# Expert stage of a six-sublayer network: routing, zero columns, scatters and the rotary opening in another order

## The diff under test

All eight scatters of the first half are issued in the cross block. The zero columns of the rotary parts, filled by ScalarE as the expert block opens, are filled after tiles 6 and 8, one of q and k each; a small GELU takes their place at the opening. VectorE routes the second half ahead of the weight copies of steps 0 and 2 instead of behind them; TensorE makes logits and counts behind the `expert` of the same step. The second half is scattered behind three stores instead of four, and GpSimd's cosine step moves to the start of the block. The rotary opening (add, layer norm, projection of q and k) moves behind the last tile on all engines, and the projection of v of the first half moves from the rotary block to there, into bank 6.

```diff
-def narrow_prepare_scalar(act, k, n, s):
-    for which in "qk":
-        pad = n.parts[which][:, :, :, NSEG * HD:SEG]
...
+def narrow_prepare_scalar(act, k, n, s, which):
+    pad = n.parts[which][:, :, :, NSEG * HD:SEG]
...
@@ cross block, gpsimd
-            route_scatter_pool(pool, k, m, 0, range(SCATTERS_EARLY))
+            route_scatter_pool(pool, k, m, 0, range(CHOICES * HT))
...
-SCATTERS_EARLY = 7
-ROUTED_BY = 4
-HOME_AT = 22
-TURN_AT = 27
+ROUTED_BY = 3
+PADS_AT = (6, 8)
@@ expert block, gpsimd
-            route_scatter_pool(pool, k, m, 0, range(SCATTERS_EARLY, CHOICES * HT))
+            pool.wait_ge(hidden_ready, 1)
+            box_cosine_pool(pool, box, 0)
             for j in range(SLOT_TILES):
                 if j == ROUTED_BY:
                     route_wait_pool(pool, m, 1)
                     route_scatter_pool(pool, k, m, 1, range(CHOICES * HT))
-                    box_cosine_pool(pool, box, 0)
@@ expert block, vector
             for j in range(SLOT_TILES - WEIGHT_RING):
-                copy_weights(dve, m, j + WEIGHT_RING)
+                if j not in (LOGITS_AFTER - 1, COUNTS_AFTER - 1):
+                    copy_weights(dve, m, j + WEIGHT_RING)
                 if j == LOGITS_AFTER - 1:
                     dve.wait_ge(m.logits_then_counts, 1)
                     step(route_logits_vector(dve, k, m, ROUTE_BANK))
                     for c in range(CHOICES):
                         route_pick_vector(dve, k, m, 1, c)
+                    copy_weights(dve, m, j + WEIGHT_RING)
                 elif j == COUNTS_AFTER - 1:
                     dve.wait_ge(m.logits_then_counts, 2)
                     step(route_counts_vector(dve, k, m, ROUTE_BANK))
                     route_slots_vector(dve, k, m, 1)
+                    copy_weights(dve, m, j + WEIGHT_RING)
                     route_shares_vector(dve, k, m, 1)
...
-                elif j == HOME_AT:
-                    add_half(dve, k, turn, 0)
-                elif j == HOME_AT + 1:
-                    norm_stats(dve, k, rotary, 0)
-                elif j == HOME_AT + 2:
-                    norm_root(dve, k, rotary, 0)
-                elif j == HOME_AT + 3:
-                    norm_z_vector(dve, k, rotary, 0)
+            add_half(dve, k, turn, 0)
+            norm_vector_half(dve, k, rotary, 0)
             norm_zT_vector(dve, k, rotary, ROUTE_BANK)
@@ expert block, scalar
-            narrow_prepare_scalar(act, k, turned, rotary)
+            act.activation(h[:, 0, 0:E], k.w["gate"], ACT.Gelu_apprx_tanh)
...
-                elif j == TURN_AT - 1:
-                    norm_z_scalar(act, k, rotary, 0)
+                elif j in PADS_AT:
+                    narrow_prepare_scalar(act, k, turned, rotary, "qk"[PADS_AT.index(j)])
             weigh(SLOT_TILES - 1)
+            norm_z_scalar(act, k, rotary, 0)
@@ expert block, tensor
-                    elif j == LOGITS_AFTER:
-                        route_logits_tensor(pe, k, s, 1, ROUTE_BANK).then_inc(m.logits_then_counts, 1)
-                    elif j == COUNTS_AFTER:
-                        route_counts_tensor(pe, k, m, 1, ROUTE_BANK).then_inc(m.logits_then_counts, 1)
-                    elif j == TURN_AT:
-                        norm_tensor(pe, k, rotary, 0, ROUTE_BANK)
-                    elif j == TURN_AT + 1:
-                        wait_zT(pe, rotary, 0)
-                        project_half(pe, k, rotary, ROUTE_BANK, k.zT, k.w["wq1"], 0)
-                        project_half(pe, k, rotary, CHUNK_BANK, k.zT, k.w["wk1"], 0)
                 if j >= 1 and j != HALF_TILES:
                     expert(j - 1)
+                if j == LOGITS_AFTER:
+                    route_logits_tensor(pe, k, s, 1, ROUTE_BANK).then_inc(m.logits_then_counts, 1)
+                elif j == COUNTS_AFTER:
+                    route_counts_tensor(pe, k, m, 1, ROUTE_BANK).then_inc(m.logits_then_counts, 1)
+            norm_tensor(pe, k, rotary, 0, ROUTE_BANK)
+            wait_zT(pe, rotary, 0)
+            project_half(pe, k, rotary, ROUTE_BANK, k.zT, k.w["wq1"], 0)
+            project_half(pe, k, rotary, CHUNK_BANK, k.zT, k.w["wk1"], 0)
+            pe.wait_ge(weighted, SLOT_TILES - 2)
+            project_half(pe, k, rotary, VALUES_BANK, k.zT, k.w["wv1"], 0)
...
-VALUES_BANK = 7
+VALUES_BANK = OUT_BANKS[0]
@@ rotary block, tensor
-            project_half(pe, k, s, VALUES_BANK, k.zT, W["wv1"], 0)
```

More of the change, by code:

```diff
@@ L872, in narrow_prepare @@
     step(pool.memset(n.parts["k"][:, :, :, NSEG * HD:SEG], 0.0))
-def narrow_prepare_scalar(act, k, n, s):
-    for which in "qk":
-        pad = n.parts[which][:, :, :, NSEG * HD:SEG]
-        zero = k.minus[:, :, :].rearrange("p h (t c) -> p t h c", t=NT)
-        act.activation(pad, zero, ACT.Copy, scale=0.0).then_inc(s.prep, 1)
+def narrow_prepare_scalar(act, k, n, s, which):
+    pad = n.parts[which][:, :, :, NSEG * HD:SEG]
+    zero = k.minus[:, :, :].rearrange("p h (t c) -> p t h c", t=NT)
+    act.activation(pad, zero, ACT.Copy, scale=0.0).then_inc(s.prep, 1)
 def narrow_prepare_rest(pool, n, s):
```

## What the kernel has to compute

```python
x = x + cross_attention(_layernorm(x), ctx, ...)
# third: mixture of experts
gate_probs = jax.nn.softmax(jnp.einsum('bnd,de->bne', xn, gate_w), axis=-1)
top_k_probs, top_k_idx = jax.lax.top_k(gate_probs, 2)
top_k_weights = top_k_probs / jnp.sum(top_k_probs, axis=-1, keepdims=True)
comb = jnp.sum(jax.nn.one_hot(top_k_idx, E) * top_k_weights[..., None], axis=2)
h = jax.nn.gelu(jnp.einsum('bnd,edf->benf', xn, w1))
x = x + jnp.einsum('bne,bend->bnd', comb, jnp.einsum('benf,efd->bend', h, w2))
# fourth: attention with rotary positions
q, k, v = xn @ w_q.T, xn @ w_k.T, xn @ w_v.T
q, k = _apply_rope(q, cos, sin), _apply_rope(k, cos, sin)
x = x + softmax(q @ k.T / sqrt(8)) @ v @ w_o.T
```

## Where the time went without the edit

| what | value |
|---|---|
| median of three runs | 616.43 us |
| the profiled execution: its own time / its span | 614.33 us / 612.5 us |
| mean granted TensorE clock | 0.908 |
| TensorE matmul, busy | 496.5 us (81%) |
| VectorE, busy | 371.2 us (61%) |
| ScalarE, busy | 279.3 us (46%) |
| GpSimd, busy | 128.7 us (21%) |
| one expert tile in mid-stage, GELU (L1690) to GELU | 201.41 to 203.20: 1.79 us |
| weight copies, L1411 | 30 of 752 ns |

### One profiled run, no edit

The page is one execution under the profiler, slowest core; times in us unless marked ns, Lnnn a source line. Parts: engine busy times, 40 slices in busy tenths (PEclk is TensorE's granted clock), DMA queues, the critical chain, the costliest instruction groups (busy, mean ns, idle before and its releaser), DMA issues. The chain is left out here.

```text
span 612.5 us, 11628 instructions
## 1 busy us (share of the span) xinstructions
PE 496.5 (81%) x4634; PEld 351.5 (57%) x4637; DVE 371.2 (61%) x819; ACT 279.3 (46%) x395; POOL 128.7 (21%) x132
## 2 busy tenths in 40 slices
PE   4976576888469996536789888799999999999785
PEld 3754334544258996524355464685686568658553
DVE  5375796797626455487778458367536635762544
ACT  3464363667456463434567733462157135124012
POOL 2680000000404875400000027207203400000000
PEclk9997687899759998868699989899999999999797
DMA  9200000240020450292000011005301620460001
GB/s 297 101 0 1 1 1 1 85 193 2 32 70 29 106 200 32 65 229 65 1 2 3 1 42 28 1 3 148 59 1 77 73 22 2 103 63 7 1 1 35
DMA packets 29000, 33.38 MB, mean 55 GB/s; under 512 B 3412, under 2 KB 25588, under 8 KB 28628
## 3 DMA queue, kind: packets, MB, share of 16 engines
q1 hardware_dynamic: 27188, 28.62, 19.1%
q0 software_dynamic: 1472, 3.03, 1.4%
q10 hardware_dynamic: 288, 1.00, 0.5%
HBM read 24.19 MB, written 10.44 MB: 57 GB/s over the span
## 5 line engine op out<-in xcount | busy, mean ns | idle before, releaser
L2253 DVE SCALAR_TENSOR_TENSOR box_e<-ps,box_e 128x512 f32<-128x512 f32 x64 | 41.0, 684 | 45.0 <-PE ps L2120 45.0
L2202 ACT ACTIVATE box_e<-ps 128x1024 f32<-128x1024 f32 x32 | 32.8, 1024 | 60.7 <-PE ps L2104 60.3
L1062 ACT ACTIVATE cross_e<-ps 128x1024 f32<-128x1024 f32 x32 | 32.7, 1022 | 30.2 <-PE ps L986 30.1
L1411 DVE COPY tile_weights<-expert_weights 128x1024 f32 x30 | 22.5, 752 | 37.8 <-PE ps L1740 25.2
L1062 ACT ACTIVATE rotary_e<-ps 128x1024 f32<-128x1024 f32 x32 | 32.8, 1024 | 26.7 <-PE ps L986 26.2
L2238 DVE TENSOR_REDUCE box_top<-ps 128x4 f32<-128x1024 f32 x32 | 38.4, 1215 | 6.7 <-PE ps L2088 5.9
L1157 DVE TENSOR_REDUCE rotary_top<-ps 128x4 f32<-128x1024 f32 x32 | 37.8, 1218 | 5.7 <-PE ps L968 5.0
L1157 DVE TENSOR_REDUCE cross_top<-ps 128x8 f32<-128x1024 f32 x32 | 37.7, 1220 | 5.6 <-PE ps L968 5.1
L2188 ACT ACTIVATE box_factors<-ps 128x1024 f32<-128x1024 f32 x8 | 8.2, 1023 | 70.2 <-PE ps L2141 70.2
L2088 PE MATMUL ps<-box_k,box_q 64*128 64x256 f32 x256 | 35.5, 400 | 2.7 <-DVE box_top L2238 2.4
L2120 PE MATMUL ps<-box_sums,box_pairs 42*128 42x128 f32 x512 | 36.2, 283 | 0.9 <-DVE box_e L2253 0.9
(11 more groups left out here) (295 smaller groups left out, 1064.6 us busy)
## 6 DMA issues: line engine op xcount, KB each, us to landing
expert_weights<-in_experts SPq DMA_DIRECT2D x1, 4096.0 KB, 13.4
box_pairs<-pair_features SPq DMA_DIRECT2D x64, 64.0 KB
pair_features<-late_box_feat SPq DMA_DIRECT2D x3, 1024.0 KB
wide<-in_wide SPq DMA_DIRECT2D x4, 512.0 KB, 8.3
slots<-in_empty_slots SPq DMA_DIRECT2D x2, 975.0 KB, 12.0
late_box_rows<-in_box_rows SPq DMA_DIRECT2D x3, 512.0 KB, 5.2
box_pairs<-size_waves SPq DMA_DIRECT2D x16, 80.0 KB
pair_features<-early_box_feat SPq DMA_DIRECT2D x1, 1024.0 KB
```

Source lines behind the costliest of these rows:

```text
L1062: act.activation(n.e[:, r % 4, :, :].rearrange("p g c -> p (g c)"), k.ps[:, bank:bank + 2, :].rearrange("p a c -> p (a c)"), ACT.Exp, scal ...
L1411: dve.tensor_copy(m.w[j % WEIGHT_RING][:, :], m.experts[:, bass.ds(column, 2 * F)]).then_inc(m.w_copied, 1)
L2202: ins_ = act.activation(e[:, (KB * b + item[2]) % 3, 4 * item[3]:4 * item[3] + 4, :].rearrange("p (c a) q -> p a c q", a=2), k.ps[:, bank: ...
L2253: ins_ = dve.scalar_tensor_tensor(out=part, in0=k.ps[:, G_BANK + 2 * (n % 2) + r, :] .rearrange("p (h q) -> p h q", h=H), scalar=1e-6, in1 ...
```

## A guess before measuring

A chain through all engines (scatter and load back, thirty expert tiles on TensorE, rotary opening) was taken to set the end; -1.5 + 0.4 + 0.5 - 3 - 1 = -4.6 us gave 612.0 us, range 608.0 to 616.5.

## Measured

Change in run time: -1.1%.

The changed kernel takes 608.81 us (median of nine runs, 606.24 to 610.44) against 616.43 us; the ratio is 0.9889, 95% interval [0.986, 0.9918], so 6.8 us less by the ratio, by its interval 5.1 to 8.6. Its profiled execution has a span of 606.7 us and a mean granted clock of 0.905 (before: 612.5 us and 0.908).

What follows compares the result with a forecast made beforehand.

Steps and rivals of the forecast that it cites:

- The opening behind the last tile: End of the expert stage: with ScalarE free of tiles, the last split comes about 3 us earlier: -3.
- The values' projection out of the rotary block's start: Start of the rotary block: ScalarE waits there for the values' projection until 258.50; moving it away gives -1 us.
- The earlier scatter: Front of the expert block: eighth scatter put in the cross block, slots come about 1.5 us sooner: -1.5.
- The block boundary opens 1.3 us later: Expert block's start: the eighth scatter keeps the boundary open some 1.3 us longer, so the second half's layer norm starts later.
- ScalarE's zero columns cost nothing at the opening: Expert block's opening, kernel before: the zero columns, 3.71 us on ScalarE, cost nothing there.
- they cost about 0.4 us: Zero columns among the expert tiles: each piece of 1.85 us meets about 1.6 us of slack: +0.4.
- The order of routing and weight copies: Expert tiles: weight copies behind the picks and slots come later and may stall TensorE once: +0.5 us.

## Review

### Why the prediction was right in its direction and short in its size

The prediction named 612.0 us, range 608.0 to 616.5, from a sum of -4.6 us; measured are 608.81 us and -6.8 us by the ratio. The main cause of the measured gain is the back of the change (the rotary opening and, behind it, the values' projection, both moved behind the last expert tile), and foremost the opening. With the opening and the values' projection moved and nothing else, the kernel takes 610.28 us beside 613.36 us, 4.0 us less by the ratio; with the whole change but the opening left among the tiles it takes 611.75 us beside 613.98 us, and its ratio keeps only 1.8 us of the 6.8. By places in the timelines the opening is worth 2.8 to 3.2 us and the values' projection 1.7. No part but the opening shows in the time by itself: with the zero columns, the values' projection or the routing order alone put back the kernel took 607.37, 607.67 and 608.38 us, and with the eighth scatter alone put back 609.53 us, all within the noise of 608.81. Their terms below are differences between places in single traces, and the places of the whole change are counted from the last step of the first half's routing, ahead of everything that was changed. The half clock is TensorE's granted clock of 0.50 (1.2 GHz).

Rows of the kernel before that the readings below use: of TensorE, then VectorE and ScalarE at the split, then TensorE and VectorE at the start of the rotary block.

```profile
188.38 0.18 PE L1427 MATMUL ps<-picked,below 128*128 128x32 bf16 x1 [0.16 <-DVE moe_odds L1467]
...
193.53 1.16 PE L1740 MATMUL ps<-tile_weights,hidden 128*128 128x128 f32 x8 [1.20 <-ACT hidden L1690]
...
240.68 1.16 PE L221 MATMUL ps<-const,z 128*128 128x128 f32 x4 [4.77 <-DVE z L169]
241.63 1.91 PE L1740 MATMUL ps<-tile_weights,hidden 128*128 128x128 f32 x8
...
247.13 0.69 DVE L1789 TENSOR_TENSOR rotary_full<-z 128x512 f32<-128x512 f32 x1
...
250.54 2.94 ACT L919 ACTIVATE rotary_parts<-rotary_full 128x1536 bf16<-128x1536 f32 x3
...
256.41 2.05 PE L1257 MATMUL ps<-weights,zT 128*128 128x128 f32 x8 [6.18 <-PEq L1582]
...
258.26 3.40 PE L962 MATMUL ps<-identb,rotary_parts 128*128 128x128 bf16 x32
...
260.21 0.69 DVE L1153 COPY rotary_k<-ps 128x1024 bf16<-128x1024 bf16 x1 [4.12 <-PE ps L962]
```

**The opening behind the last tile, predicted -3: held.** From the GELU of tile 26 (of tiles 0 to 29) to the last bfloat16 split it is 21.24 us before and 18.42 after, and 21.60 when the opening alone goes back: 2.8 to 3.2 us. The way was as forecast: a rotation that starts about 1 us sooner, and a ScalarE that is then free of tiles. Among the tiles VectorE reached the normed rows by steps between weight copies; TensorE waited 4.8 us for them, and ran its next eight products at the half clock (1.91 us, 1.06 in mid-stage). With the opening behind the tiles the last expert result is weighed nine us sooner. Nearly all of that is spent on the serial opening, and the rotation starts only 0.9 us sooner behind that GELU (10.70 us in place of 11.59). What remains came from ScalarE: before, rotated q lay ready at 247.82 (247.13 + 0.69), but ScalarE weighed tiles until 250.64 and began to split at 250.54; now q is ready at 243.63 and the split begins at 243.67.

**The values' projection out of the rotary block's start, predicted -1: too small.** It is worth 1.7 us: from the last split to the first copy of k in the rotary block it is 4.81 us before, 3.07 after, 4.80 with the projection alone put back. The forecast priced ScalarE's wait for the values. What the copy of k waits for is TensorE: the eight products of that projection stand ahead of the transposes of q and k and run at the half clock (2.05 us), after 6.2 us without work in the kernel before.

**The earlier scatter, predicted -1.5: held, but it needs its companion.** The GELU of the first tile comes 1.76 us sooner, and 1.64 of that go when the eighth scatter alone goes back into the expert block. The block boundary opens 1.3 us later, as forecast (ScalarE's first operation behind it 11.96 us from the common row before, 13.24 after). That ScalarE's zero columns cost nothing at the opening was true of the kernel before only, whose rows came late: put back there beside the early scatter, they make TensorE wait 1.69 us for ScalarE, and the first GELU comes 1.1 us later. Among the tiles, where the change has them, they cost about 0.4 us, as predicted.

**The order of routing and weight copies, predicted to cost 0.5: the step that failed.** The prediction saw weight copies coming later, and not what the old order costs. With the old order alone put back, TensorE waits 1.29 us for VectorE's picks (the choice of experts), which stand behind a weight copy, and then 1.20 us for the GELU behind the routing's exponential; with the new order there is no wait for the picks, the other is 0.82 us, and no late weight copy stalls a tile. In the kernel before, the first of these waits was only 0.16 us, as TensorE had been at the half clock until shortly ahead of it, and the second 1.20 us. So the new order gains, by an estimate from these waits, about 0.5 us against the kernel before, where the clock rose late, and about 1.6 us where it rises early.

**TensorE's clock, left out of the sum: about -1.6 between these two traces.** It rose from 1.2 to 2.4 GHz 10.07 us behind the first GELU before and 6.63 after. In the changed kernel and in the one with only the opening put back, whose instructions are the same up to there, it rose at 6.63 and 4.49 us, and the first needed 1.02 us more from tile 0 to tile 14. At that rate the 3.44 us between before and after are an estimated 1.6 us; with 0.5 gained by the order and 0.4 lost to the zero columns that makes the measured difference from tile 0 to tile 14, 34.21 us before and 32.51 after. The Trainium skill, "TensorE: Matmul & The Clock Gate", section "What's actually happening", says that the number of slow products at the start differs between runs of the same kernel. The two traces with the same instructions agree, here in mid-kernel. In the two kernels with scatter, zero columns and order as before (the kernel before, and that with only the back of the change) it rose at 10.07 and 9.95 us, in the six others, with at least two of these three parts changed, between 4.49 and 6.80. So the early rise seems to come with the new front, yet no part of it, put back alone, brought the late rise back; which parts together make it was not tried, and stays open. GpSimd's two moves (the second half scattered one store sooner, the cosine step earlier) were not put back at all; from tile 14 to tile 15, where the second half's rows come in, it is 3.75 us both before and after.

**And back again.** At the first copy of k the changed kernel is 8.0 us ahead, at the end of the span 6.0. The program is the same from there on, yet that stretch took 352.29 us before, 354.35 after, and between 353.15 and 357.52 in the six others. It went with the granted clock: the four traces with a mean of 0.83 in the first 85 us of that stretch needed 352.29 to 353.33 us, the four with 0.80 to 0.82 needed 354.35 to 357.52. So the 2.1 us given back are no part of the forecast, and that the time came this near to it owes something to chance. That is also why a term of one or two us can be read in the timeline and not in the time.

### What to carry to other kernels

An overlap that makes the bottleneck engine wait for a serial chain can cost more than doing the chain behind the work: compare, from a common row, when the chain's last consumer starts in either place, and which other engine is then free to take its output. When one part brings an input sooner, look at what fills that time on the engine that takes it; work that was free there may stop being free. To price parts of one or two us, count places in the timelines from a row ahead of the change, with the clock of each stretch beside them, rather than compare whole times.

### What the runs showed of the hardware that was not expected

TensorE stayed at the half clock for long while it was nearly always busy: in the kernel before, 7.84 us of matrix work in the 8 us from 177 to 185, all at a granted clock of 0.50, which rose only at 186.2. The row is of its stretch view (from:to us, us, busy us of PE, PEld, DVE, ACT and POOL with counts, granted clock, DMA share, GB/s):

```profile
177.00:185.00 8.00, 7.84 (x36) 7.64 (x37) 0.24 (x1) 3.25 (x7) 0.32 (x1) 0.50 0.00 0
```

And the cost of two switches of ScalarE's function table, for the routing's exponential and back to GELU, is only partly hidden. These rows are ScalarE's timeline in the changed kernel:

```profile
186.43 1.28 ACT L1520 ACT_TABLE_LOAD   x1
187.73 0.21 ACT L1520 ACTIVATE moe_odds<-moe_odds 128x4 f32<-128x4 f32 x1
187.95 1.28 ACT L1684 ACT_TABLE_LOAD   x1
189.25 0.60 ACT L1684 ACTIVATE hidden<-ps 128x512 f32<-128x512 f32 x1
```

One exponential of 0.21 us occupies ScalarE for 2.8 us, and TensorE waits 0.82 us for the GELU behind it. The Trainium skill, "ScalarE: Activation LUTs", section "What ACT_TABLE_LOAD costs", has about 1.28 us for the load and about 1.38 us for a drain that comes with it. Each load takes 1.28 us here too; but no gap for a drain stands in these rows, where each operation starts 0.01 to 0.02 us behind the end of the one before.
